# A perceiver layer on one core: halves in the expert attention, a shorter scan path, and three smaller moves

## Chip, cores and metric

One core of one Trainium2 chip. The metric is the device time of one execution in microseconds (us). The engines are TensorE (PE; its weight loads are PEld), VectorE (DVE), ScalarE (ACT), GpSimd (POOL) and SyncE (SP), which only asks for transfers here. "L627" is line 627 of the kernel.

## The reference, cut to what matters

A layer over x (256 tokens of 512 channels) and a context of 25,088 rows, in float32.

```python
x = x + cross_attention(layernorm(x), ctx)           # 16 heads of 32, softmax over 25,088 keys
# second block, on u = layernorm(x)
y = rmsnorm(u, norm_w)
y_conv = conv1d(y, conv_w, width 3, per channel) + conv_b
y_ssm = scan over tokens: h = tanh(a) * h + b * y
s = u + y_conv + y_ssm
z = rmsnorm(s, mlp_norm_w)
x = x + s + (silu(z @ w_gate + b_gate) * (z @ w_up + b_up)) @ w_down + b_down
# third block, on v = layernorm(x): 16 experts of 64 channels
logits = normalize(v) @ normalize(sim) - sigmoid(gates)
mask = logits > 0; where none is, the two largest
rw = softmax(relu(logits) over mask)
q, k, v = sum over experts of rw * (v @ proj)        # 256 x 64 each
attn = softmax(causal(q k^T / 8)) v
x = x + sum over experts of (rw * attn) @ o_proj
```

## The kernel before

Float32 products are made as three products of rounded parts: high times high, high times low, low times high. A "split" is ScalarE rounding the high part (`..._hi`) and VectorE or GpSimd subtracting it (`..._lo`).

The instructions of each engine are written out by hand in the order in which that engine runs them; only the loop over key blocks is a loop. Engines are held together by semaphores (`wait_ge`, `then_inc`); a waiting instruction holds up everything behind it on its engine.

**Opening.** TensorE makes queries, then in `begin` the keys (K0 to K3) and values (V0 to V3) of the first block of 512 keys with `project`: 12 products each, 4 over the channel tiles for each of (weight high, context high), (weight low, context high), (weight high, context low). Between them come sample scores (S), from which VectorE takes maxima; TensorE turns them, ScalarE negates them (`neg_max`, L1046), and SyncE sends them by way of DRAM (L412, L414) into a row of the query stack. In SyncE's order these two transfers stand between the two halves of the key stacking (`stack_keys`, 12 transfers each). The first scores (L656) wait for the second of them (`max_placed`) and for the last value (`v_done`).

**Loop.** 49 blocks: TensorE projects the next block (L624, L627), makes scores (L656) and weighted sums (L668); ScalarE makes exponentials; VectorE adds them.

**Second block.** After the output projection (L776) a branch that isn't taken (`general_path`) is jumped over. VectorE makes y0 and z (L1398). TensorE runs `idle_products` (L583: ones times ones, two matmuls each), turns y0 (L819) and z (L826). ScalarE copies the turned y (L1135), scales it into `drive` (L1139) and `conv` (L1141); VectorE scans `drive` into `state` (L1405), adds the left and right taps to `conv` (L1409, L1413); TensorE adds `state` to the bank that holds z; VectorE adds `conv` into `xinT` (L1418). ScalarE rounds it times the norm's weight (`zz_hi`), VectorE makes `zz_lo`. Then TensorE runs the f loop over 16 hidden tiles of 128 (gate and up products L882, down products L860, two tiles later). The norm's root is applied to the products (L1440), so the squares (`sum_squares`, L839) are summed behind f = 0, and VectorE's first L1440 waits for them.

**Third block.** TensorE turns z3 (L899), makes logits (L909) and six items of 24 products (L952): queries, keys, values, each for the two halves of the tokens. VectorE splits weights (`lo_part`, L1367), makes the routing weights (L1499 to L1529; the two largest by comparing all 16 x 16 pairs), and for each item weighs (L1541) and adds up (L1546). Scores of all 256 x 256 are copied by ScalarE, masked by GpSimd (L573), exponentiated, turned, multiplied with the values; VectorE normalises and mixes (L1557), TensorE turns (L975), the result is split (L1200, L1563), and 48 output products (L986) and an add (L1568) end the kernel.

Of the kernel before, what the change touches and what calls it, by code (L numbers as in the profile page):

```python
# [21 lines left out]
F32 = mybir.dt.float32  # L22
# [5 lines left out]
P = 128  # L28
# [27 lines left out]
PROJ_BANK = [0, 6, 2, 0, 6, 0]  # L56
# [42 lines left out]
def perceiver_layer(nc, x_d, ctx_d, wq_d, wk_d, wv_d, wo_d, rows_d, small_d, wgate_d, wup_d, wdown_d, wproj_d, oproj_d,  # L99
                    out_d):  # L100
    with ExitStack() as es:
# [23 lines left out]
        before = sb(es, "before", [P, EXPERTS, EXPERTS], F32)  # L125
# [99 lines left out]
        def down_chunk(w, ch):  # L225
# [17 lines left out]
        sc = free[:, 3968:4480].rearrange("p (t k) -> p t k", t=QT)  # L243
        pr = free[:, 4480:4992].rearrange("p (t k) -> p t k", t=QT)
        prT = free[:, 4992:5504].rearrange("p (k q) -> p k q", k=QT)
        att = free[:, 5504:5632].rearrange("p (t d) -> p t d", t=QT)
# [3 lines left out]
        ahead, equal = (free[:, at:at + QT * EXPERTS * EXPERTS].rearrange("p (t e f) -> p t e f", t=QT, e=EXPERTS)  # L250
                        for at in (4480, 7680))
# [33 lines left out]
        class Run:  # L285
# [13 lines left out]
            def sums(self, b):  # L299
# [22 lines left out]
         escores_scaled, pr_ready, prT_copied) = (sem(n) for n in (  # L322
             "var_rooted", "squared", "msq_rooted", "gate_done", "z3T_copied", "gated_exp",
             "qkT_copied", "escores_scaled", "pr_ready", "prT_copied"))
        masked = sem("masked")
        before_set = sem("before_set")
# [48 lines left out]
        def _(sp):  # L375
# [31 lines left out]
            def move(r):  # L407
# [88 lines left out]
        def _(pool):  # L496
# [43 lines left out]
            with general_path(pool):  # L540
# [21 lines left out]
                for ch in range(2):  # L562
# [4 lines left out]
            pool.memset(before[:, :, :], 1.0).then_inc(before_set, 1)  # L567
            pool.wait_ge(before_set, 1)
            pool.affine_select(out=before[:, :, :], in_=before[:, :, :], compare_op=ALU.is_ge, fill=0.0, base=-1,
                               pattern=[[1, EXPERTS], [-1, EXPERTS]], channel_multiplier=0).then_inc(before_set, 1)  # L570

            pool.wait_ge(escores_scaled, 1)
            pool.affine_select(out=sc, in_=sc, compare_op=ALU.is_ge, fill=LOWEST, base=0,  # L573
                               pattern=[[P, QT], [-1, T]], channel_multiplier=1).then_inc(masked, 1)
# [3 lines left out]
        def _(pe):  # L578
# [40 lines left out]
            def project(r, b, kind, n, bank):  # L619
# [208 lines left out]
            for c in range(CT):  # L828
                pe.wait_ge(scanned, c + 1)
                pe.matmul(ps[:, c, 0:T], ident[:, :], state[:, c, :], start=False, stop=True, skip_group_check=True  # L830
                          ).then_inc(z_turned, 1)

            idle_products(24, 5)

            def sum_squares():

                for c in range(CT):
# [772 lines left out]
```

## Time and profile before

| | |
|---|---|
| median of 3 runs | 2033.81 us (2033.80 to 2035.13) |
| the profiled execution | 2034.29 us, of which the span of the trace 2032.5 us |
| mean granted TensorE clock | 0.998 of full speed (2.4 GHz) |
| opening, to the first score | 0 to 46.83 us |
| loop over the key blocks | to about 1855 us |
| second block | from 1866.62 us (first add of the projection) to 1963.43 us |
| third block | from there to 2032.5 us |

In a row of the timeline stand the start, the busy time and then engine, line, operation, tile written and tiles read, shapes, how many instructions were merged, and in brackets the idle time ahead with what ended it ("issue": nothing that the profile shows). Times of merged instructions are a sum.

### The profile page before, as it was taken

The numbers are of one execution on the slowest core, as the hardware profiler recorded it, in microseconds if no ns is written. First come the engines' busy times: TensorE is split into PE (matmuls) and PEld (weight loads), VectorE is DVE, ScalarE is ACT, GpSimd is POOL, SyncE is SP. The second block draws the span as 40 slices with busy tenths as digits, with TensorE's granted clock in tenths as the row PEclk, the third lists the DMA queues.
The fourth block names the chain that finished last, engine by engine and source line by source line (L and its number), as shares of the span: only waits on it lengthen the run. The fifth ranks groups of instructions, "written<-read, shape, count | busy, mean of one in ns | idle before, by whom it ended". The sixth has DMA issues, their size and how long they took to land.

```text
span 2032.5 us, 41080 instructions
## 1 busy us (share of the span) xinstructions
PE 2011.1 (99%) x15315; PEld 1607.8 (79%) x15315; DVE 1473.5 (72%) x1570; ACT 1072.6 (53%) x1279; POOL 18.8 (1%) x23
## 2 busy tenths in 40 slices
PE   9999999999999999999999999999999999998999
PEld 7787787778777877787787778777877787785997
DVE  6777777777777777777777777777777777775776
ACT  4555555555555555555555555555555555554551
POOL 1000000000000000000000000000000000001000
PEclk9999999999999999999999999999999999999999
DMA  7445445444444454454444544544544445437230
GB/s 213 117 115 132 98 101 134 111 109 110 114 121 99 111 134 100 100 130 114 110 107 114 124 99 107 134 104 103 124 114 115 102 114 129 98 84 252 82 135 11
DMA packets 112809, 234.83 MB, mean 116 GB/s; under 512 B 20129, under 2 KB 21889, under 8 KB 106497
## 3 DMA queue, kind: packets, MB, share of 16 engines
q1 hardware_dynamic: 112770, 234.32, 46.4%
q8 instruction: 23, 0.38, 0.1%
q14 instruction: 16, 0.13, 0.0%
HBM read 77.95 MB, written 0.54 MB: 39 GB/s over the span
## 4 chain that ended last, share of the span: by engine, by line
PE 96%; DVE 2%; ACT 1%; issue 1%; DMA 1%; SPq 0%; POOLq 0%; ACTq 0%; DVEq 0%
PE ps L627 26%; PE ps L624 26%; PE ps L656 19%; PE ps L668 17%; PE ps L882 2%; PE ps L860 1%; PE ps L583 1%; PE ps L986 1%; DMA arena<-in_wk 1%; DVE wdown L1546 0%; PE ps L776 0%; DVE wdown L1541 0%; DVE wup_r L1367 0%; PE ps L642 0%; ACT arena L1028 0%
## 5 line engine op out<-in xcount | busy, mean ns | idle before, releaser
L1272 DVE TENSOR_TENSOR arena<-arena 128x1024 f32<-128x1024 f32 x392 | 480.5, 1226 | 387.4 <-ACT arena L1028 366.7
L1028 ACT ACTIVATE arena<-ps 128x1024 f32<-128x1024 f32 x392 | 380.8, 1024 | 476.6 <-PE ps L656 395.8
L1272 DVE TENSOR_TENSOR arena<-arena,probs_high 128x1024 f32<-128x1024 f32 x390 | 477.8, 1225 | 58.0 <-ACT probs_high L1028 33.4
L656 PEld LDWEIGHTS ps<-q_stack,k_stack 97*128 97x128 f32 x3136 | 421.5, 191 | 69.3 <-issue 40.9
L656 PE MATMUL ps<-q_stack,k_stack 97*128 97x256 f32 x3136 | 450.7, 286 | 4.0 <-ACT arena L1028 2.0
L1028 ACT ACTIVATE probs_high<-ps 128x1024 f32<-128x1024 f32 x392 | 380.2, 1025 | 118.5 <-DVE arena L1272 78.9
L627 PE MATMUL ps<-ctx_high,w_split 128*128 128x512 f32 x1568 | 392.8, 393 | 1.9 <-DVE staging_r L1237 1.9
L624 PE MATMUL ps<-w_split,ctx_high 128*128 128x512 f32 x1568 | 392.9, 393 | 0.0
L627 PEld LDWEIGHTS ps<-ctx_high,w_split 128*128 128x128 f32 x1568 | 282.3, 189 | 52.7 <-issue 2.3
L624 PEld LDWEIGHTS ps<-w_split,ctx_high 128*128 128x128 f32 x1568 | 281.9, 189 | 50.5
L1035 ACT ACTIVATE k_split<-ps,small 128x512 fp32r<-128x512 f32 x196 | 135.1, 690 | 239.7 <-PE ps L627 239.6
L624 PE MATMUL ps<-w_split,staging_r 128*128 128x512 f32 x784 | 209.6, 389 | 0.0
L627 PE MATMUL ps<-staging_r,w_split 128*128 128x512 f32 x784 | 209.5, 389 | 0.0
L668 PE MATMUL ps<-arena 128*32 128x256 f32 x3136 | 191.0, 385 | 0.0
L668 PE MATMUL ps<-probs_high,arena 128*32 128x256 f32 x3136 | 187.1, 379 | 0.0
L1257 DVE SCALAR_TENSOR_TENSOR k_split<-ps,small,k_split 128x512 fp32r<-128x512 f32 x196 | 147.0, 750 | 41.7 <-ACT k_split L1035 41.7
L624 PEld LDWEIGHTS ps<-w_split,staging_r 128*128 128x128 f32 x784 | 147.2, 188 | 30.6
L627 PEld LDWEIGHTS ps<-staging_r,w_split 128*128 128x128 f32 x784 | 147.2, 188 | 30.5
L668 PEld LDWEIGHTS ps<-arena 128*32 128x32 f32 x3136 | 92.6, 110 | 85.4 <-issue 35.2
L668 PEld LDWEIGHTS ps<-probs_high,arena 128*32 128x32 f32 x3136 | 102.1, 110 | 67.1 <-ACT probs_high L1028 0.2
L1264 DVE TENSOR_TENSOR arena<-ps,rows 128x512 f32<-128x512 f32 x196 | 134.2, 685 | 5.6 <-PE ps L624 5.6
L1299 DVE TENSOR_TENSOR staging_r<-staging,ctx_high 128x512 fp32r<-128x512 f32 x188 | 128.2, 682 | 0.0
(227 smaller groups left out, 775.7 us busy)
## 6 DMA issues: line engine op xcount, KB each, us to landing
k_stack<-k_split SPq DMA_DIRECT2D x1176, 128.0 KB, 2.5
staging<-in_ctx SPq DMA_DIRECT2D x49, 1024.0 KB, 5.5
wup<-in_wup SPq DMA_DIRECT2D x2, 2048.0 KB, 11.9
wup<-in_wproj SPq DMA_DIRECT2D x2, 2048.0 KB, 10.8
wgate<-in_wgate SPq DMA_DIRECT2D x1, 3072.0 KB, 15.9
wdown<-in_wdown SPq DMA_DIRECT2D x1, 3072.0 KB, 23.9
wgate<-in_wproj SPq DMA_DIRECT2D x1, 2048.0 KB, 8.8
oproj<-in_oproj SPq DMA_DIRECT2D x1, 2048.0 KB, 14.6
```

The lines of the kernel that those rows point to most:

```text
L583: pe.matmul(ps[:, bank, 0:P], ones[:, :], ones[:, :], start=True, stop=True)
L624: mm = pe.matmul(ps[:, bank, :], context(b, s)[:, c, n * P:(n + 1) * P], w_sb[:, 2 + w, c, :], start=(i == 0), stop=(i == len(terms) - 1))
L627: mm = pe.matmul(ps[:, bank, :], w_sb[:, w, c, n * P:(n + 1) * P], context(b, s)[:, c, :], start=(i == 0), stop=(i == len(terms) - 1))
L656: mm = pe.matmul(ps[:, 2 * (s % 2) + j // 2, (j % 2) * T:(j % 2 + 1) * T], stk[0:STACK, HG * g + j, kt * P:(kt + 1) * P], q_stk[0:STACK, H ...
L668: mm = pe.matmul(ps[j * DH:(j + 1) * DH, 4 + g // 2, (g % 2) * T:(g % 2 + 1) * T], v_sb[:, b[1], kt, (HG * g + j) * DH:(HG * g + j + 1) * DH],
L882: mm = pe.matmul(ps[:, 4 + f % 2, half * T:(half + 1) * T], w[:, c, at:at + P], z_part[:, c, :], start=(i == 0 and c == 0), stop=(i == 2 a ...
L1028: act.activation(probs(s), ps[:, 2 * (s % 2):2 * (s % 2) + 2, :], ACT.Exp, scale=SCALE).then_inc(exp_done, 1)
L1035: act.activation(k_sb[:, 0, g, :], ps[:, bank, :], ACT.Identity, bias=par("b_k")[:, g:g + 1]).then_inc(kh_done, 1)
L1257: v.scalar_tensor_tensor(k_sb[:, 1, g, :], ps[:, bank, :], par("b_k")[:, g:g + 1], k_sb[:, 0, g, :].bitcast(F32), ALU.add, ALU.subtract).t ...
L1264: v.tensor_tensor(v_sb[:, b[1], kt, :], ps[:, bank, :], rows[:, 0, :], ALU.add).then_inc(v_done, 1)
L1272: v.tensor_tensor(acc[:, HG * g:HG * (g + 1), :], acc[:, HG * g:HG * (g + 1), :], probs(s), ALU.add).then_inc(summed, 1)
L1299: v.tensor_tensor(context(b, 1)[:, c], staging[:, b[1], c], context(b, 0)[:, c].bitcast(F32), ALU.subtract).then_inc(ctx_lo_done, 1)
```

## The change

Opening: `begin` waits for the high context parts only; in K0 a wait for the low parts stands at the ninth product. ScalarE asks for the two transfers of the maxima, the first behind L1046, the second behind its next instruction.

Second block: the idle products ahead of the turns of y0 and behind the z products go away. ScalarE scales `drive` straight from the bank and copies y behind it. The taps are added to `state`, and TensorE adds `conv` and then `state` to the bank. ScalarE rounds `zz_hi` from the bank, then copies `xinT`, then squares. VectorE makes the gate's first low weights behind the taps, adds the four squares in two steps, and one product sums them. In f the order of the six products changes, and the gate's low weights are waited for at the fourth.

Third block: z3 is turned, rounded and split by half of the tokens; 12 and 4 idle products remain of 24, 8, 10 and 12. ScalarE's root comes behind these copies, its split of the output weights ahead of the routing's exponential. The two largest are found by two maxima with a countdown against ties. The items come in the order queries, keys, values of the first half, then of the second. Scores of the first half are 128 x 128; the mask is added by a product with `causal`, written by GpSimd early. The soft-max is read from the bank, the mix's weights take in the normalisation, mix and output go by half, and the pieces are put between products of other work. GpSimd makes the output weights' low part, which VectorE made, once the first item has been weighed.

The core of the diff (plain renames and declarations left out):

```diff
-PROJ_BANK = [0, 6, 2, 0, 6, 0]
+PROJ_BANK = [0, 6, 2, 0, 6, 2]
+ORDER = [(0, 0), (1, 0), (2, 0), (0, 1), (1, 1), (2, 1)]
...
-                sp.wait_ge(max_negated, r.before + 1)
-                sp.dma_start(max_dram, neg_max[:, :].bitcast(F32)).then_inc(max_stored, 16)
-                sp.wait_ge(max_stored, 16 * (r.before + 1))
-                sp.dma_start(q_stk[3 * DH:STACK, :, :].bitcast(F32),
-                             max_dram.rearrange("(o h t) q -> o h (t q)", o=1, t=QT)).then_inc(max_placed, 16)
...
+            for e in range(EXPERTS):
+                pool.memset(countdown[:, :, e:e + 1], float(EXPERTS - e)).then_inc(countdown_set, 1)
+            pool.wait_ge(proj_used, 1)
+            pool.wait_ge(hi_done["oproj"], 1)
+            for half in range(2):
+                part = slice(half * ET // 2, (half + 1) * ET // 2)
+                pool.tensor_tensor(oproj_lo[:, part, :], oproj[:, part, :], oproj_hi[:, part, :].bitcast(F32),
+                                   ALU.subtract).then_inc(lo_done["oproj"], 1)
...
+                    if lows is not None and i == 2 * CT:
+                        pe.wait_ge(ctx_lo_done, lows)
...
-                pe.wait_ge(ctx_lo_done, CT * (r.past + 1))
+                pe.wait_ge(ctx_hi_done, CT * (r.past + 1))
...
-            idle_products(20, 5)
...
             for c in range(CT):
-                pe.wait_ge(scanned, c + 1)
+                pe.wait_ge(y_scaled, CT + c + 1)
+                pe.matmul(ps[:, c, 0:T], ident[:, :], conv[:, c, :], start=False, stop=False, skip_group_check=True)
+            for c in range(CT):
+                pe.wait_ge(right_added, c + 1)
                 pe.matmul(ps[:, c, 0:T], ident[:, :], state[:, c, :], start=False, stop=True, skip_group_check=True
                           ).then_inc(z_turned, 1)
-            idle_products(24, 5)
...
+                pe.wait_ge(squares_added, 2)
+                pe.matmul(ps[:, 0, 0:T], ones[:, :], squares[:, 0, :], start=True, stop=True).then_inc(sums_made, 1)
...
+                for i, (half, w, z_part) in enumerate(((0, g_hi, zz_hi), (1, u_hi, zz_hi), (1, u_lo, zz_hi),
+                                                       (0, g_lo, zz_hi), (0, g_hi, zz_lo), (1, u_hi, zz_lo))):
+                    if i == 3 and f % CF == 0:
+                        pe.wait_ge(lo_done["wgate"], ch + 1)
+                    if i == 4 and f == 0:
+                        pe.wait_ge(zz_lo_done, CT)
...
-            idle_products(24, 5)
-            pe.wait_ge(z3_ready, QT)
+            idle_products(12, 5)
             for t in range(QT):
+                pe.wait_ge(z3_ready, t + 1)
                 for c in range(CT):
+                    mm = pe.transpose(ps[:, 2 + t, c * P:(c + 1) * P], z3[:, t, c * P:(c + 1) * P], ident[:, :])
+                mm.then_inc(z3_turned, 1)
+                if t == 0:
+                    idle_products(4, 5)
...
+            for i, (w, t) in enumerate(ORDER):
+                if i == 2:
+                    pe.wait_ge(z3T_copied, QT)
+                if i >= 3:
+                    pe.wait_ge(proj_used, i - 2)
+                if i == 1:
+                    turn_logits()
+                if i == 4:
+                    turn_queries(0)
+                for half in range(2):
+                    if i == 4 and half == 1:
+                        expert_scores(0)
+                    if i == 5:
+                        if half == 0:
+                            turn_exps(0)
+                        else:
+                            attend_experts(0)
...
+                        if n == 2:
+                            pe.wait_ge(z3_lo_done, t + 1)
+                            if i == 5 and half == 1:
+                                turn_queries(1)
+                                turn_mixed(0, 0)
+                                turn_mixed(0, 1)
...
+            expert_scores(1)
...
+                    if i == 1 and t == 0:
+                        turn_exps(1)
                     if i == 2:
+                        if t == 0:
+                            attend_experts(1)
...
+                        if i == 2 and t == 0 and e == 5:
+                            turn_mixed(1, 0)
+                        if i == 0 and e % 4 == 0:
+                            pe.wait_ge(mix_hi_done, 2 * t + e // 4 + 1)
...
+                        act.wait_ge(max_negated, r.before + 1)
+                        act.dma_start(max_dram, neg_max[:, :].bitcast(F32)).then_inc(max_stored, 16)
                 act.activation(fewcol[:, 7, 0:1], ones[:, 0:1], ACT.Exp)
+                act.wait_ge(max_stored, 16 * (r.before + 1))
+                act.dma_start(q_stk[3 * DH:STACK, :, :].bitcast(F32),
+                              max_dram.rearrange("(o h t) q -> o h (t q)", o=1, t=QT)).then_inc(max_placed, 16)
...
+            for c in range(CT):
+                act.activation(drive[:, c, :], ps[:, 6 + c // 2, (c % 2) * T:(c % 2 + 1) * T], ACT.Copy,
+                               scale=taps[:, c, 3:4]).then_inc(y_scaled, 1)
             act.activation(yT, ps[:, 6:8, :], ACT.Copy).then_inc(yT_copied, 1)
...
+            for c in range(CT):
+                act.wait_ge(z_turned, c + 1)
+                act.activation(zz_hi[:, c, :], ps[:, c, 0:T], ACT.Copy, scale=par("mlp_w")[:, c:c + 1]
+                               ).then_inc(zz_hi_done, 1)
+            act.activation(xinT, ps[:, 0:CT, 0:T], ACT.Copy).then_inc(xin_ready, 1)
...
             for c in range(CT):
+                v.wait_ge(scanned, c + 1)
+                v.scalar_tensor_tensor(state[:, c, 1:T], yT[:, c, 0:T - 1], taps[:, c, 0:1], state[:, c, 1:T], ALU.mult,
                                        ALU.add).then_inc(left_added, 1)
...
+            for n in (2, 1):
+                v.wait_ge(squared, CT)
+                if n == 1:
+                    v.wait_ge(squares_added, 1)
+                v.tensor_tensor(squares[:, 0:n, :], squares[:, 0:n, :], squares[:, n:2 * n, :], ALU.add
+                                ).then_inc(squares_added, 1)
...
+            for i, (w, t) in enumerate(ORDER[:5]):
+                v.wait_ge(proj_made, i + 1)
+                weigh(i, t, slice(0, EXPERTS)).then_inc(proj_used, 1)
+                v.wait_ge(proj_used, i + 1)
+                add_up(qkv[:, w, t, :], i, slice(0, EXPERTS)).then_inc(qkv_ready, 1)
+                if i == 3:
+                    row_maximum(0)
+            out_weights(0)
+            mix(0)
+            v.wait_ge(last_half_made, 1)
+            chained(weigh(5, 1, slice(0, HE)))
+            chained(add_up(first_sum, 5, slice(0, HE)))
+            v.wait_ge(last_half_made, 2)
+            chained(weigh(5, 1, slice(HE, EXPERTS)))
+            row_maximum(1)
+            mix_low(0)
+            chained(add_up(qkv[:, 2, 1, :], 5, slice(HE, EXPERTS)))
```

## Rows read from the trace of the kernel before

**Rows 1.** The page: busy time by engine, and the chain that ended last.
```profile
PE 2011.1 (99%) x15315; PEld 1607.8 (79%) x15315; DVE 1473.5 (72%) x1570; ACT 1072.6 (53%) x1279; POOL 18.8 (1%) x23
...
PE 96%; DVE 2%; ACT 1%; issue 1%; DMA 1%; SPq 0%; POOLq 0%; ACTq 0%; DVEq 0%
```

**Rows 2.** The timeline of the opening.
```profile
15.45 2.19 ACT L1007 ACTIVATE ctx_high<-staging 128x512 fp32r<-128x512 f32 x4 [0.64 <-DMA staging<-in_ctx]
17.05 2.49 DVE L1237 TENSOR_TENSOR staging_r<-staging,ctx_high 128x512 fp32r<-128x512 f32 x4
...
19.68 2.07 PE L627 MATMUL ps<-ctx_high,w_split 128*128 128x512 f32 x8 [1.94 <-DVE staging_r L1237]
...
31.07 1.22 DVE L1283 TENSOR_REDUCE maxima<-ps 128x8 f32<-128x1024 f32 x1
...
31.61 1.90 PE L642 MATMUL ps<-k_split,early_r 128*128 128x128 f32 x16
...
40.17 0.27 ACT L1046 ACTIVATE neg_max<-ps 32x128 fp32r<-32x128 f32 x1 [7.15 <-PE ps L681]
...
42.63 0.59 SPq L412 DMA_DIRECT2D max_dram<-neg_max  x1
...
44.60 0.28 SPq L414 DMA_DIRECT2D q_stack<-max_dram  x1
...
45.65 0.69 DVE L1264 TENSOR_TENSOR arena<-ps,rows 128x512 f32<-128x512 f32 x1 [2.03 <-PE ps L624]
...
46.83 1.19 PE L656 MATMUL ps<-q_stack,k_stack 97*128 97x256 f32 x8 [1.23 <-DVE arena L1264]
```

**Rows 3.** The timeline of the second block, ahead of the f loop.
```profile
1869.96 1.72 PE L583 MATMUL ps<-ones 128*128 128x128 f32 x13 [1.61 <-issue]
...
1870.86 1.00 DVE L1398 TENSOR_SCALAR early<-early,mv,scales 128x512 f32<-128x512 f32 x2
...
1875.46 4.59 PE L583 MATMUL ps<-ones 128*128 128x128 f32 x27 [3.79 <-issue]
...
1879.89 1.04 PE L819 MATMUL ps<-ident,early 128*128 128x128 f32 x8
...
1882.64 2.44 DVE L1405 TENSOR_TENSOR_SCAN early<-decay,early 128x256 f32<-128x256 f32 x4 [7.66 <-ACT early L1139]
...
1886.55 1.67 DVE L1413 SCALAR_TENSOR_TENSOR early<-staging,taps,early 128x255 f32<-128x255 f32 x4
...
1893.91 1.89 PE L839 MATMUL ps<-early,ones 128*128 128x256 f32 x8
...
1898.54 0.69 DVE L1440 TENSOR_TENSOR x_sb<-ps,arena 128x512 f32<-128x512 f32 x1
```

**Rows 4.** Stretches of 1 us: busy by engine, PEclk, DMA share, GB/s.
```profile
1875.00:1876.00 1.00, 0.54 (x3) 0.53 (x3) 0.00 (x0) 0.00 (x0) 0.00 (x0) 0.53 1.06 442
...
1878.00:1879.00 1.00, 1.00 (x8) 1.00 (x8) 0.00 (x0) 0.00 (x0) 0.00 (x0) 0.76 0.97 383
```

**Rows 5.** The timeline where GpSimd splits weights beside VectorE.
```profile
1857.26 9.01 POOL L534 TENSOR_TENSOR wup_r<-wup,arena_r 128x2048 fp32r<-128x2048 f32 x2 [1826.72 <-ACT arena_r L1075]
...
1861.47 1.26 DVE L1323 TENSOR_TENSOR early<-ps,early 128x256 f32<-128x256 f32 x3
```

**Rows 6.** The timeline of the third block.
```profile
1963.43 5.52 PE L583 MATMUL ps<-ones 128*128 128x128 f32 x48
...
1979.52 0.18 DVE L1499 TENSOR_TENSOR route<-ps,scales 128x32 f32<-128x32 f32 x1
...
1986.54 1.23 DVE L1541 TENSOR_TENSOR wdown<-ps,route 128x1024 f32<-128x1024 f32 x1
...
1989.71 1.22 DVE L1541 TENSOR_TENSOR wdown<-ps,route 128x1024 f32<-128x1024 f32 x1
...
2018.19 2.06 PE L986 MATMUL ps<-staging_r,wdown_r 128*128 128x512 f32 x8 [0.33 <-ACT wdown_r L1200]
...
2029.36 0.69 DVE L1568 TENSOR_TENSOR early<-ps,early 128x512 f32<-128x512 f32 x1 [4.75 <-PE ps L986]
```

More of the change, by code:

```diff
@@ L1204, in _ @@
+            for half in range(2):
+                mix_hi_part(1, half)
         @block.vector
@@ L1470, in _ @@
                 chained(v.bn_aggr(mv[:, t, :], stats[:, t, :]))
-            for t in range(QT):
                 v.tensor_scalar(z3[:, t, :], x2[:, t, :], mv[:, t, 0:1], None, ALU.subtract).then_inc(z3_ready, 1)
@@ L1514, in _ @@
-            chained(v.tensor_tensor(ahead, other, own, ALU.is_gt))
-            chained(v.tensor_tensor(equal, other, own, ALU.is_equal))
-            v.wait_ge(before_set, 2)
-            chained(v.tensor_tensor(equal, equal, before.rearrange("p (o e) f -> p o e f", o=1).to_broadcast(each), ALU.mult))
-            chained(v.tensor_tensor(ahead, ahead, equal, ALU.add))
-            chained(v.tensor_reduce(chosen, ahead, AX_X, ALU.add))
-            chained(v.tensor_scalar(chosen, chosen, 2.0, None, ALU.is_lt))
+            chained(v.tensor_scalar(fewcol[:, 2, :], fewcol[:, 0, :], 0.0, None, ALU.is_le))
@@ L1561, in _, with weigh @@
-            for t in range(QT):
-                v.wait_ge(mix_hi_done, t + 1)
-                v.tensor_tensor(mix_lo[:, :, t * P:(t + 1) * P], ps[:, (0, 6)[t]:(0, 6)[t] + 2, :].rearrange(
-                    "p b (e q) -> p (b e) q", q=P), mix_hi[:, :, t * P:(t + 1) * P].bitcast(F32), ALU.subtract
-                    ).then_inc(mix_lo_done, 1)
+            HE = EXPERTS // 2
+            def weigh(i, t, experts):
+                n = experts.stop - experts.start
+                bank = PROJ_BANK[i] + experts.start // HE
+                return v.tensor_tensor(weighted[:, i % 2, experts.start * EH:experts.stop * EH].rearrange(
+                    "p (e d) -> p e d", e=n), ps[:, bank:bank + n // HE, :].rearrange("p b (e d) -> p (b e) d", d=EH),
+                    in_weights[:, t, experts].rearrange("p (e o) -> p e o", o=1).to_broadcast([P, n, EH]), ALU.mult)
@@ new lines, in add_up, with row_maximum @@
+            def add_up(dst, i, experts):
+                return v.tensor_reduce(dst, weighted[:, i % 2, experts.start * EH:experts.stop * EH].rearrange(
+                    "p (e d) -> p d e", d=EH), AX_X, ALU.add)
+            def row_maximum(t):
+                v.wait_ge(escores_made, t + 1)
+                chained(v.tensor_reduce(fewcol[:, 6, t:t + 1], ps[:, 4 + t, 0:(t + 1) * P], AX_X, ALU.max))
+                v.tensor_scalar(fewcol[:, 4, t:t + 1], fewcol[:, 6, t:t + 1], -(float(EH) ** -0.5), None, ALU.mult
+                                ).then_inc(rowmax_ready, 1)
@@ new lines, in out_weights, with mix @@
+            def out_weights(t):
+                v.wait_ge(pr_ready, t + 1)
+                chained(v.reciprocal(fewcol[:, 7, t:t + 1], fewcol[:, 5, t:t + 1]))
+                chained(v.tensor_scalar(route[:, 4, t, :], weights[:, t, :], fewcol[:, 7, t:t + 1], None, ALU.mult))
+            def mix(t):
+                v.wait_ge(attended, t + 1)
+                at = 2 * P * (1 - t)
+                for half in range(2):
+                    experts = slice(half * HE, (half + 1) * HE)
+                    v.tensor_tensor(mixed[:, t, half * HE * EH:(half + 1) * HE * EH].rearrange("p (e d) -> p e d", e=HE),
+                                    ps[:, 4 + t, at:at + EH].rearrange("p (o d) -> p o d", o=1).to_broadcast([P, HE, EH]),
+                                    route[:, 4, t, experts].rearrange("p (e o) -> p e o", o=1).to_broadcast([P, HE, EH]),
+                                    ALU.mult).then_inc(mixed_ready, 1)
```

326 lines of the change are left out of this document (144 added, 182 removed).

## The prediction

> **What bounds the kernel now.** I read the page first: TensorE is busy for 99% of the span and carries 96% of the chain that ended last [rows 1]. That chain lies almost wholly in the loop over the 49 key blocks, which the diff doesn't touch, so what can move lies ahead of the loop (0 to 46.83 us) and behind it (from about 1855 us). A busy TensorE says little behind the loop, where L583 multiplies ones by ones to bridge waits. So I read the timeline of both ends and looked, at each hand-over, for what came last. In the opening it is ScalarE, VectorE and one DMA [rows 2]; between the attentions an instruction fetch and then a scan that passes through four engines [rows 3]; in the expert part VectorE, and then a serial chain of soft-max, mix and output product [rows 6]. The profiled execution took 2034.29 us, a span of 2032.5 and 1.79 around it; the median of the three runs, 2033.81, is 0.48 lower. The gains are read in the profiled span and taken off the median. 0.2% is 4.1 us, about what a measurement of this kernel can tell from no change.
>
> **Part 1, the opening.** K0 now needs only the context's high parts. ScalarE has them at 15.45 + 2.19 = 17.64; today K0 starts at 19.68, released by the low parts [rows 2]. It may start 1.9 us earlier. Its ninth product then comes at about 19.7, when the low parts (17.05 + 2.49 = 19.54) are there, so the new wait, behind which K0's last four products and all later TensorE work are queued, costs nothing. Little of the 1.9 is kept: the third group of sample scores waits for the first maxima, 31.07 + 1.22 = 32.29 on VectorE, whose queue doesn't move, and it runs today from the middle of 31.61 to 33.51, 32.56. I keep 0.2.
>
> The transfers of the maxima leave SyncE's queue, where they stand behind twelve stacking transfers. They are asked for at 42.63 and 44.60, 1.97 apart. The first score starts at 46.83. The profile names VectorE's last value as its releaser, but that is done at 45.65 + 0.69 = 46.34; the second transfer, by the 1.97 of the first, lands at 46.6, so I take it for the true one. ScalarE has the maxima at 40.17 + 0.27 = 40.44, and can ask for the second at about 42.5: landed by 44.6. ScalarE's cost of asking is not in the trace. SyncE's was 0.59 and 0.28, and ScalarE has nothing else to do until the first scores, which hides it; without that cover it would be 0.9. The key stacking behind it on SyncE starts some 2 us earlier, and nobody waits for it yet. I keep 0.4. Part 1 gives 0.6; the bounds are 0 and 2.3 (all of 1.9 and 0.4).
>
> **Part 2, scan, convolution, gating.** Today 20 idle products (40 matmuls) stand ahead of the turns of y0. y0 is ready at 1870.86 + 1.00 = 1871.86 but turned from 1879.89 to 1880.93: the idle matmuls stop at 1871.68 and go on at 1875.46, for "issue", that is, released by nothing that the profile shows [rows 3]. This is the first stretch of code behind the jump over the untaken branch, and 8 MB of weights keep the DMA engines full then, so I take the stall for code that arrives late. 13 matmuls and their loads ran ahead of it. Without idle products the 8 turns are the first of these and fit: they end at about 1873.3 (1.04 at the full clock, some more for a slow second half). The stall then hits the turns of z. The clock granted from 1875 on was 0.53, behind 3.79 us without work, and 0.76 from 1878 on [rows 4]; 27 matmuls took 4.59 there, where 48 take 5.52 [rows 6]: a slow start costs 1.5.
>
> From the turned y, ScalarE now scales the drives straight from the bank, where it copied y for 1.02 us first. The scan started 1.71 behind the turn and starts 0.75 behind it, at 1874.05. Scan, left taps and right taps took from 1882.64 to 1886.55 + 1.67 = 1888.22, so they end 5.6 later, at 1879.65. TensorE has 16 z matmuls (1.95 today), 8 for conv, which are new, and 8 for state, 0.236 each by the sums of squares (1.89 for 8): 5.7 us, or 7.2 with the slow start, so 1875.46 + 7.2 = 1882.65. TensorE is last. The idle products behind z ran while TensorE waited, and go without a cost but the clock's (rival D). ScalarE rounds the last channel tile and the gating starts at 1883.3. The gate's low weights, moved behind the taps (2.29, to 1881.95, wanted now at the fourth of the six products of f), are hidden under the turns of z; uncovered they cost 2.29. The low z parts wait for ScalarE's copy (1.02), then take 1.67: 1886.0, where TensorE stalls 0.8 us. What sets the loop is the root: two adds of squares (0.69 and 0.42) to 1887.2, the sum by 2 matmuls in place of 8 to 1887.8, and from there as today from 1895.80 to the first scaling at 1898.54, 2.74: 1890.5, 8.0 ahead. From then on order and waits of the f loop are the old ones, so all 8.0 arrive. With no stall the state follows the taps (1880.2): 10.7. With the stall ahead of the y turns: 6.8.
>
> The rows show that a gap lowers the clock [rows 4]. The Trainium skill, TensorE: Matmul & The Clock Gate, "What's actually happening", says that the clock is granted by how busy the array has been, which speaks against taking idle products away. An estimate by that rule, with all of z, conv and state at the low level: 11.4 us instead of 7.2, and 3.8 instead of 8.0.
>
> **Part 3, the experts.** Times are those of the old trace, so that part 2 counts once. The idle matmuls from 1963.43 fall from 48 to 24 [rows 6], and with turns by half the first expert product comes 3 us earlier. That gains nothing: VectorE has the same weight splits of 2.29 ahead of the routing, and ScalarE's root and its table load now stand behind four copies of 0.7. I find the routing's start at 1979.9, 0.4 later. It takes 7.02 today, from 1979.52 to 1986.54: 16 small instructions and five over 512 elements (0.72 each), so 0.214 a small one. Now it is 26 small ones, 5.6, to 1985.5.
>
> An item (weigh, add up) takes 3.17, by 1986.54 and 1989.71. Today six of them, two output splits and the mask's wait follow on VectorE. Five take 15.85, and the first row maximum 0.45: 2001.8. Then TensorE bounds, at 0.2265 a product (48 from 2018.19 to 2029.06, 0.3 ahead of the last add). Item 3 starts when its bank is free, 1986.7, and takes 5.45: 1992.2; item 4 with turns and scores 1998.5; then it waits for the first half's exponentials (item 3 on VectorE 1998.2, its maximum 0.45, ScalarE 0.6) until 1999.2. Item 5 with exponentials, attention and mix turned in between ends at 2006.5, the second half's scores at 2007.2. The first output half takes 5.45, with 1.0 of turns and 0.5 of waits: 2014.2; the second 5.45: 2019.6 where it was 2029.06. Of 9.4 I keep 9.0, for hand-overs. GpSimd takes over the output splits, 4.53 each by its own row [rows 5], from 1986.7 to 1995.8; they are wanted at 2007.2, so 11.4 us cover them, and late they would cost 4.53 each. Its 18 small writes ahead fall where it idles (18.8 us busy in all [rows 1]) and cost nothing. Bounds: 4.5, if each of a dozen new hand-overs costs 0.4; 11, if none does and the routing isn't late.
>
> **The sum:** 0.6 + 8.0 + 9.0 = 17.6; 2033.81 - 17.6 = 2016.2.
>
> **Rivals.**
> A. The code arrives in time: 2.7 more, 2013.5. The diff removes many instructions just there. Against it: the DMA engines are as full at that time as before.
> B. The expert part is bound by hand-overs: 4.5 less, 2020.7. For it: the halves pass through four engines, and each engine's queue is in order; against it: TensorE has products to fill with.
> C. GpSimd's subtractions hold VectorE up: 9.06 on VectorE's items, 2025.3. Against it: VectorE's normalisations (L1323) run beside GpSimd's splits at 0.42 each [rows 5]. The Trainium skill, Perfetto Trace Analysis, Optimizing Scalar/DVE Operations, warns that the two share a read port, so work passed between them may gain nothing. No row shows them in each other's way.
> D. Slower: TensorE, without idle products, stays at 1.2 GHz in the f loop. That loop runs 64.9 us from 1898.54 to 1963.43, bound by TensorE, and would take twice that, 64.9 more: 2081. It decides once more than 43 us run slow (half of that is 17.6 + 4.1). Against it: behind the gap the clock came back during the idle matmuls [rows 4].
> E. The gains don't arrive (another stall of late code in each part): within 4.1 of 2033.8.
>
> **How the numbers follow.** My forecast 0.60, A 0.14, B 0.13, C 0.07, D 0.03, E 0.03. The forecast's own range is 2014.5 to 2019. The range reaches from A with the best of part 3 (2012) to past B (2022.5) and leaves out C, D and E. Faster takes all but D and E: 0.94; same 0.03; slower 0.03.
>
> **What would show it.** K0 at 17.8, the first score at 46.2. The y turns ending ahead of a stall, scan 0.75 behind them, the first scaling near 1890. Routing of 5.6 us; no VectorE instruction longer beside GpSimd; the output products near 2007. Wrong would be a low clock beyond the first f, a stall at 1872 ahead of the turns, or TensorE waiting between the expert items.

## The result, and the profile after

The changed kernel takes 2013.76 us (median of 4 runs, 2010.8 to 2014.23), the kernel before 2034.19 beside it (2033.8 to 2035.13): a ratio of 0.9896, 95% interval 0.9879 to 0.9913, so 17.7 to 24.6 us faster. A second set of runs gave 2015.53 against 2034.39, 0.9904 (0.9888 to 0.9921). The forecast of 17.6 less lies just below the lower edge of the first interval and inside the second; the forecast time of 2016.2 is 2.4 and 0.7 above the two medians. The first median lies below the forecast's own range (2014.5 to 2019), at the time of rival A (2013.5), whose condition wasn't met; the second lies inside that range.

The profiled execution took 2013.5, a span of 2011.7, 20.8 less than before. The work falls into five stretches, each read from its first and last instruction:

| stretch | before | after | difference | forecast |
|---|---|---|---|---|
| opening, to the first score | 46.83 | 45.31 | -1.52 | -0.6 |
| key blocks, to the first reciprocal | 1810.70 | 1809.11 | -1.59 | 0 |
| from there to the first scaling | 41.01 | 33.15 | -7.86 | -8.0 |
| f loop, to the last down product | 64.89 | 64.91 | 0.02 | 0 |
| experts, to the end | 69.07 | 59.22 | -9.85 | -9.0 |

The page says as little of it as before [rows 1]: TensorE 99% busy, 96% of the chain.

```profile
PE 1994.2 (99%) x15154; PEld 1590.4 (79%) x15154; DVE 1468.7 (73%) x1582; ACT 1073.1 (53%) x1285; POOL 27.5 (1%) x40
...
PE 96%; DVE 3%; ACT 0%; issue 0%; POOL 0%; DVEq 0%; ACTq 0%; POOLq 0%
```

The timeline of the opening, which answers to [rows 2]:

```profile
13.89 2.19 ACT L1038 ACTIVATE ctx_high<-staging 128x512 fp32r<-128x512 f32 x4 [0.40 <-DMA staging<-in_ctx]
...
15.72 2.49 DVE L1288 TENSOR_TENSOR staging_r<-staging,ctx_high 128x512 fp32r<-128x512 f32 x4
...
16.57 1.91 ACT L1045 ACTIVATE w_split<-arena 128x2048 fp32r<-128x2048 f32 x1 [0.49 <-DMA arena<-in_wv]
...
18.49 2.19 PE L631 MATMUL ps<-ctx_high,w_split 128*128 128x512 f32 x8
...
29.57 1.22 DVE L1334 TENSOR_REDUCE maxima<-ps 128x8 f32<-128x1024 f32 x1
...
39.41 0.38 ACTq L1080 DMA_DIRECT2D max_dram<-neg_max  x1
...
42.37 0.47 ACTq L1083 DMA_DIRECT2D q_stack<-max_dram  x1
...
45.31 1.22 PE L660 MATMUL ps<-q_stack,k_stack 97*128 97x256 f32 x8 [0.78 <-DVE arena L1315]
```

K0 follows the q products without a gap, at 18.49 and not at the 17.8 that I named, and the context's low parts are done at 15.72 + 2.49 = 18.21, before it: here the old wait would have cost nothing. ScalarE asks for the two transfers in 0.38 and 0.47.

The timeline between the attentions [rows 3]:

```profile
1868.92 1.12 PE L823 MATMUL ps<-ident,early 128*128 128x128 f32 x8 [3.69 <-DVE early L1445]
...
1870.29 1.19 PE L830 MATMUL ps<-ident,arena 128*128 128x128 f32 x5 [0.25 <-DVE arena L1445]
1870.65 2.44 DVE L1450 TENSOR_TENSOR_SCAN early<-decay,early 128x256 f32<-128x256 f32 x4 [0.42 <-ACT early L1179]
...
1872.68 2.51 PE L830 MATMUL ps<-ident,arena 128*128 128x128 f32 x11 [1.20 <-issue]
...
1874.99 3.10 PE L834 MATMUL ps<-early,ident 128*128 128x256 f32 x8
...
1877.92 1.89 PE L837 MATMUL ps<-early,ident 128*128 128x256 f32 x8
...
1880.38 0.74 PE L886 MATMUL ps<-early_r,gate_hi 128*128 128x256 f32 x4 [0.56 <-ACT early_r L1188]
...
1883.00 0.74 PE L886 MATMUL ps<-early_r,gate_hi 128*128 128x256 f32 x4 [0.45 <-DVE early_r L1465]
...
1887.57 0.69 DVE L1490 TENSOR_TENSOR x_sb<-ps,arena 128x512 f32<-128x512 f32 x1
```

y is turned ahead of the stall; 5 of the 16 products of z are too, 13 in all, and the other 11 stand behind 1.20 of "issue". The convolution's eight products take 3.10, the state's eight 1.89: the clock. The same windows as [rows 4], busy by engine, then PEclk, DMA share and GB/s; 0.50 is 1.2 of 2.4 GHz:

```profile
1875.00:1876.00 1.00, 1.00 (x4) 0.82 (x4) 1.00 (x4) 0.00 (x0) 0.00 (x0) 0.50 1.07 393
...
1878.00:1879.00 1.00, 1.00 (x6) 0.87 (x5) 0.43 (x1) 0.45 (x2) 0.00 (x0) 1.00 1.03 389
```

The timeline of the experts [rows 6], with GpSimd's split beside VectorE's items [rows 5]:

```profile
1952.48 2.84 PE L585 MATMUL ps<-ones 128*128 128x128 f32 x24
...
1968.24 0.18 DVE L1549 TENSOR_TENSOR route<-ps,scales 128x32 f32<-128x32 f32 x1
...
1973.87 1.23 DVE L1587 TENSOR_TENSOR wdown<-ps,route 128x1024 f32<-128x1024 f32 x1
...
1975.13 2.01 DVE L1592 TENSOR_REDUCE wdown<-wdown 128x64 f32<-128x1024 f32 x1
1975.18 9.21 POOL L575 TENSOR_TENSOR gate_hi<-oproj,staging_r 128x2048 fp32r<-128x2048 f32 x2 [110.96 <-DVE wdown L1587]
1977.06 1.22 DVE L1587 TENSOR_TENSOR wdown<-ps,route 128x1024 f32<-128x1024 f32 x1
...
1995.67 2.08 PE L1015 MATMUL ps<-staging_r,wdown_r 128*128 128x512 f32 x8
...
2008.54 0.69 DVE L1647 TENSOR_TENSOR early<-ps,early 128x512 f32<-128x512 f32 x1 [3.58 <-PE ps L1015]
```

The routing takes 5.63, the items come 3.19 apart, and VectorE's instructions beside GpSimd are as long as without it.

### The profile page after: what moved, and what is told of

It is laid out like the page before. It is cut to its first block, busy times and chain, and to the rows that moved or that the text cites. A ratio compares the mean times of both kernels' runs of the same rounds, so it can differ in the third digit from the quotient of the medians.

```text
span 2011.7 us, 40798 instructions
## 1 busy us (share of the span) xinstructions
PE 1994.2 (99%) x15154; PEld 1590.4 (79%) x15154; DVE 1468.7 (73%) x1582; ACT 1073.1 (53%) x1285; POOL 27.5 (1%) x40
## 4 chain that ended last, share of the span: by engine, by line
PE 96%; DVE 3%; ACT 0%; issue 0%; POOL 0%; DVEq 0%; ACTq 0%; POOLq 0%
PE ps L628 27%; PE ps L631 27%; PE ps L660 19%; PE ps L672 17%; PE ps L886 2%; PE ps L861 1%; PE ps L585 1%; PE ps L1015 1%; DVE wup_r L1418 0%; DVE wdown L1592 0%; PE ps L617 0%; DVE arena L1323 0%; PE ps L991 0%; DVE wdown L1587 0%; PE ps L830 0%
```

## The experiments

Times of a kernel are medians, with the kernel before run beside it on the same chip.

**One part at a time.** The kernel before with the opening's edits alone:

```diff
-                pe.wait_ge(ctx_lo_done, CT * (r.past + 1))
+                pe.wait_ge(ctx_hi_done, CT * (r.past + 1))
...
+                    if lows is not None and i == 2 * CT:
+                        pe.wait_ge(ctx_lo_done, lows)
...
+                act.dma_start(max_dram, neg_max[:, :].bitcast(F32)).then_inc(max_stored, 16)
```

> The kernel before with the opening's two edits alone (K0's wait, ScalarE asking for the maxima). Forecast: 0.6 less, 2033.2 to 2033.6, not to be told from no change by the time; in the profile K0 starts when ScalarE's high parts and the q products are done and the first score follows VectorE's last value by under 0.1. Rival (the 1.5 by which the first score came earlier in the changed kernel's profile is all the edit's): first score at 45.3 again. If instead the landing of the first transfers sets it, the first score moves with the start of ScalarE's high parts, about 31.4 behind it.

2033.82 against 2034.93: 0.9997 (0.9988 to 1.0006), no difference that can be measured. K0 started at 17.38 and the first score at 45.88, not at 45.3: the rival falls. The first score came 0.12 behind VectorE's last value (45.76), a little more than expected, and 31.0 behind the start of ScalarE's high parts (14.87), not 31.4. The timeline shows why K0 doesn't matter:

```profile
17.38 2.20 PE L624 MATMUL ps<-ctx_high,w_split 128*128 128x512 f32 x8
...
17.52 1.92 ACT L1012 ACTIVATE w_split<-arena 128x2048 fp32r<-128x2048 f32 x1 [0.47 <-DMA arena<-in_wv]
...
26.92 1.11 PE L639 MATMUL ps<-k_split,early_r 128*128 128x128 f32 x8 [0.95 <-ACT k_split L1033]
...
31.89 1.08 PE L639 MATMUL ps<-k_split,early_r 128*128 128x128 f32 x8 [0.20 <-DVE maxima L1286]
```

K0 came 2.3 earlier than before, VectorE's last value 0.58: of the 1.7 that TensorE gave back, 0.95 and 0.20 are the waits for ScalarE and VectorE shown here. These two are paced by the landing of w_v: from the start of its split (17.52 here) to the first maxima it is 13.00 or 13.01 in this profile and in those of the kernel before, the changed kernel and the one with K0's wait as it was, below.

The kernel before with the edits between the attentions alone:

```diff
-            idle_products(20, 5)
...
-                act.activation(drive[:, c, :], yT[:, c, :], ACT.Copy, scale=taps[:, c, 3:4]).then_inc(y_scaled, 1)
+                act.activation(drive[:, c, :], ps[:, 6 + c // 2, (c % 2) * T:(c % 2 + 1) * T], ACT.Copy,
+                               scale=taps[:, c, 3:4]).then_inc(y_scaled, 1)
```

> The kernel before with the edits between the attentions alone (scan, convolution, gating, no idle products). Forecast: 7.9 less, about 2026, with the y turns ahead of the stall, a low clock from 1871 to 1878 and the f loop at the 64.9 it took. Rival (the gain needs the expert edits' smaller code, so that instructions arrive sooner): less than 6 gained, the stall ahead of the y turns. From the first reciprocal behind the loop to the first scaling 33.1 by the forecast, 35 or more by the rival.

2023.59: 0.9943 (0.9928 to 0.9959), 8.3 to 14.7 us, more than the 7.9 forecast. The stretch took 33.25 (33.1 forecast), the f loop 64.90, the stall (1.10) came behind the y turns: the steps hold, the rival falls. What the time has more probably lies in the old code, which took 41.01 in the execution that I read and longer in others (below).

The kernel before with the expert edits alone:

```diff
+ORDER = [(0, 0), (1, 0), (2, 0), (0, 1), (1, 1), (2, 1)]
...
-            idle_products(24, 5)
-            pe.wait_ge(z3_ready, QT)
+            idle_products(12, 5)
...
```

> The kernel before with the expert part's edits alone. Forecast: 9.4 to 9.9 less, about 2024.5; from the last down product to the end about 59.2, routing 5.6, items 3.19 apart. Rival (the halves' hand-overs cost more when the parts ahead run as before): 62 or more from the last down product to the end.

2024.8: 0.9952 (0.9937 to 0.9968). From the last down product to the end 59.20, so all 9.9 are the expert edits' own.

**K0's wait as it was**, in the changed kernel:

```diff
-                pe.wait_ge(ctx_hi_done, CT * (r.past + 1))
+                pe.wait_ge(ctx_lo_done, CT * (r.past + 1))
```

> The changed kernel with K0's wait as it was (all low parts ahead of its first product). Theory from the changed kernel's profile: K0 is then released by the low parts at most 0.3 later than by the q products, and the third group's wait for the maxima takes that up: first score within 0.3 of 45.3 if the first transfer lands as early, the time within 1 of the changed kernel's. Rival (what the forecast took, 1.9 at K0's start and 0.2 at the first score): K0 1.9 later, first score 0.2 or more later.

2015.28: 0.9900 (0.9885 to 0.9915). w_v's split began at 19.07, K0 at 19.47, the first score at 47.34, later by the landing. Where ScalarE asks for the maxima, the first score of all profiles is the later of two sums, the start of w_v's split plus 28.3 and K0 plus 26.8:

| kernel | w_v | K0 | +28.3 | +26.8 | first score |
|---|---|---|---|---|---|
| changed | 16.57 | 18.49 | 44.87 | 45.29 | 45.31 |
| opening alone | 17.52 | 17.38 | 45.82 | 44.18 | 45.88 |
| changed, again | 17.69 | 18.02 | 45.99 | 44.82 | 45.99 |
| K0 as before | 19.07 | 19.47 | 47.37 | 46.27 | 47.34 |

The others lie within 0.1 of it as well; the 26.8 is read from the first row, the only one that K0 sets. w_v's split began between 16.57 and 19.32 in the 14 profiles. In the first row K0 sets the end, but K0 waits for the q products and not for the context; in the others w_v sets it. So K0's edit is worth little: with the old wait K0 would have come at 19.13 in the opening alone (16.50 + 2.49 for the low parts, and the 0.14 that lay between them and K0 before) and at 19.32 in the changed kernel's second profile, the first score at 45.93 and 46.12 by the second sum, 0.05 and 0.13 later than it did. In the kernel before, the first score came 0.49 behind VectorE's last value (45.65 + 0.69 = 46.34); in the profiles where ScalarE asks it comes 0.05 behind, in the opening alone 0.12. So of the 1.52 the maxima's transfers are 0.44; the rest goes with the context and w_v, which landed 1.5 earlier.

**GpSimd beside the routing.** The changed kernel's GpSimd waits for the first weighted item; this one doesn't:

```diff
-            pool.wait_ge(proj_used, 1)
             pool.wait_ge(hi_done["oproj"], 1)
```

> The changed kernel without GpSimd's wait for the first weighted item: its two subtractions then begin as soon as ScalarE has the high part, at about 1967.8, and run beside the routing on VectorE. Theory (GpSimd doesn't hold VectorE up): routing 5.6 as before, the time that of the changed kernel within 0.5. Rival (two engines that read SBUF take turns): the routing's 26 small instructions and all up to 1977 stretch, by up to 9.2 in sum, and the end is later by as much as the routing is.

2023.03: 0.9944 (0.9927 to 0.9960). My theory fell, the rival was right. The timeline of VectorE and GpSimd in the routing:

```profile
1967.62 9.49 POOL L574 TENSOR_TENSOR gate_hi<-oproj,staging_r 128x2048 fp32r<-128x2048 f32 x2 [101.37 <-ACT staging_r L1151]
...
1968.05 0.18 DVE L1548 TENSOR_TENSOR route<-ps,scales 128x32 f32<-128x32 f32 x1
1968.27 4.38 DVE L1549 TENSOR_TENSOR route<-route,siggate 128x32 f32<-128x32 f32 x1
1972.68 4.47 DVE L1551 TENSOR_SCALAR route<-route 128x32 f32<-128x32 f32 x1
1977.18 0.19 DVE L1552 TENSOR_REDUCE fewcol<-route 128x2 f32<-128x32 f32 x1
...
1982.15 1.22 DVE L1586 TENSOR_TENSOR wdown<-ps,route 128x1024 f32<-128x1024 f32 x1
```

Two small instructions take 4.38 and 4.47 in place of 0.19 and 0.18: each stands until one of GpSimd's two ends. The one ahead, which reads one operand from PSUM, takes 0.18 as ever. The routing takes 14.1, and the expert part 68.60.

The same in 16 pieces (one run):

```diff
-            pool.wait_ge(proj_used, 1)
...
-            for half in range(2):
...
+            for e in range(ET):
+                for at in (slice(0, D // 2), slice(D // 2, D)):
+                    ins = pool.tensor_tensor(oproj_lo[:, e, at], oproj[:, e, at], oproj_hi[:, e, at].bitcast(F32),
+                                             ALU.subtract)
...
```

> The changed kernel with GpSimd's subtractions in 16 pieces of 128x256 and without the wait for the first weighted item, so that they run beside the routing. Theory (each GpSimd instruction keeps VectorE's instructions that read only SBUF, two operands or a scalar form, out until it ends, and in between one gets through): such VectorE instructions take about a piece each, 0.6, and one passes per piece; routing 10 to 12, where it was 14.1 with two pieces and 5.6 with none; reductions are not held. Rival (the two share the time): the small instructions take 0.3 to 0.4 each, all 26 alike, routing under 10.

2022.27. Routing 12.19, just above the theory's 10 to 12:

```profile
1968.66 11.44 POOL L574 TENSOR_TENSOR gate_hi<-oproj,staging_r 128x256 fp32r<-128x256 f32 x16 [102.16 <-ACT staging_r L1153]
...
1969.85 0.65 DVE L1553 TENSOR_SCALAR route<-route 128x32 f32<-128x32 f32 x1
1970.54 0.19 DVE L1554 TENSOR_REDUCE fewcol<-route 128x2 f32<-128x32 f32 x1
...
1974.04 0.65 DVE L1563 TENSOR_TENSOR wdown<-wdown,countdown 128x32 f32<-128x32 f32 x1
```

Instructions with two operands in SBUF, and scalar forms from SBUF to SBUF, take 0.42 to 0.77 while GpSimd runs; reductions take 0.19. GpSimd took 11.44 for the work that took 9.21; how much of that is the cost of 16 instructions and how much the sharing, no run tells. The Trainium skill, SBUF — State Buffer, Who interferes with whom, says that VectorE's second pair of ports is GpSimd's only one and a lock for a whole instruction, needed for a second SBUF input or a two-port mode, and not by reductions. These rows agree: 4.38 and 4.47 for the two kinds beside the two long instructions, 0.19 for the reductions beside the 16 pieces.

**The splits back on VectorE**, behind the third and fourth item:

```diff
-            pool.wait_ge(proj_used, 1)
-            pool.wait_ge(hi_done["oproj"], 1)
...
+                if i in (2, 3):
+                    part = slice((i - 2) * ET // 2, (i - 1) * ET // 2)
+                    lo_part("oproj", oproj_lo[:, part, :], oproj[:, part, :], oproj_hi[:, part, :], 1)
```

> The changed kernel with the output weights' low parts back on VectorE behind the third and fourth item, 2.3 each. Theory (VectorE's items set the expert part up to the last of them): 4.5 of the gain goes, 2018.3. Rival (TensorE's products set it, VectorE has slack): under 2 goes, 2013.8 to 2015.8.

2021.49: 0.9931 (0.9914 to 0.9947), more than the theory's 4.5. The expert part took 65.86, 6.6 more. VectorE was 4.2 late with the row maximum, and TensorE then waited 4.39 for the first half's exponentials, where it had waited 0.20:

```profile
1994.88 0.44 PE L931 MATMUL ps<-ident,wdown 128*128 128x128 f32 x1 [4.39 <-ACT wdown L1239]
...
1995.00:1997.00 2.00, 2.00 (x6) 1.61 (x7) 1.97 (x2) 0.28 (x1) 0.00 (x0) 0.50 0.00 0
```

Behind that wait the clock was 0.50 up to about 2000 (the window's PEclk), and 7.96 us of products took 10.38: 2.4 of the 6.6.

**The idle products back** ahead of the y turns:

```diff
+            idle_products(20, 5)
             for t in range(QT):
                 pe.wait_ge(y0_ready, t + 1)
```

> The changed kernel with the 20 idle products put back ahead of the turns of y. Theory (the stall is late code and strikes what stands behind the first dozen matmuls): the stall comes ahead of the y turns again, these end 6 to 8 later, the first scaling comes 5.9 later (1893.5), 2019.7. Rival (the stall comes from something else, and the idle products only raise the clock): the y turns stay at 1870, no low clock from 1871 to 1878, the first scaling up to 1.5 earlier.

2022.62: 0.9939 (0.9922 to 0.9955). The stall (4.18) is ahead of the y turns, these end 9.5 later counted from the first reciprocal, and the stretch takes 39.96. The theory's place is right, but the turns were to end 6 to 8 later, and the price of 5.9 was 6.8 against 33.15. The 27 products behind the stall took 5.92 at the low clock (0.50), where they had taken 4.59 before:

```profile
1876.09 5.92 PE L585 MATMUL ps<-ones 128*128 128x128 f32 x27 [4.18 <-issue]
1881.80 1.11 PE L824 MATMUL ps<-ident,early 128*128 128x128 f32 x8
```

In the eleven profiles that ask for all weights at once, the stall ends 17.9 to 18.3 behind the first reciprocal, whether the 13 matmuls that run ahead of it are idle ones or the 8 turns of y and 5 products of z. What stands behind the first 13 only waits.

That it waits for code was argued so far; the traces' DMA records show the fetch. On queue q8, whose kind is instruction, a packet of 16 KB starts 9.8 to 10.2 behind the first reciprocal in all these profiles and the next one 15.4 to 16.0; each takes about 1. The stall ends 1.4 to 1.7 behind the end of that second packet in all eleven (16.77 and 18.26 in the changed kernel). That the packet is TensorE's code no row says; it follows from this fixed distance, here and where the packet comes earlier, below.

**Late loads.** The two 3 MB loads wait for the turned y:

```diff
             for rest, (a, z) in enumerate(((0, 1), (1, CHUNKS))):
+                if rest == 1:
+                    sp.wait_ge(y_turned, 1)
```

> The changed kernel with the two large weight loads (3 MB each) asked for only when y is turned, so that the DMA engines are idle when the code behind the branch is fetched. Theory (the stall is an instruction fetch that queues behind weights): no stall of 1.2 at the turns of z, the convolution's products at full speed sooner, the first scaling 1 to 2.7 earlier, 2011 to 2012.7, if the later weights (ready by about 1886) hold nobody up. Rival (the fetch takes that long by itself, or the stall is none): the stall stays at 1.2 and the time within 0.5; if the weights come late, the f loop grows past 65.

2013.11: 0.9894 (0.9877 to 0.9910). The time is above the theory's 2011 to 2012.7 and not to be told from the changed kernel's. All 16 products of z run without a stall, the stretch takes 30.88, the f loop 64.91; the second packet of code starts 13.28 behind the first reciprocal:

```profile
1870.47 1.90 PE L825 MATMUL ps<-ident,early 128*128 128x128 f32 x8 [3.30 <-DVE early L1447]
...
1872.17 2.82 PE L832 MATMUL ps<-ident,arena 128*128 128x128 f32 x16
...
1875.58 2.18 PE L836 MATMUL ps<-early,ident 128*128 128x256 f32 x8 [0.59 <-ACT early L1186]
```

With the down projection's first MB held back as well, and 8 idle products:

```diff
+                if rest == 0:
+                    sp.wait_ge(y_turned, 1)
...
+            idle_products(8, 5)
```

> The changed kernel with all weight loads but the gate's first MB asked for only when y is turned (the 1 MB for the down projection too), and 8 idle products (16 matmuls) ahead of the turns of y. Theory (the second stall was late code behind weights, and the low clock came from the 4.5 in which TensorE waited for y): no stall, y turned in 1.04 and not 1.9, from the first reciprocal to the first scaling 30 or less, where the changed kernel took 30.9 to 33.3; 0.9 to 3 less than the changed kernel. Rival (the idle products start as late as the 20 did, and the y turns queue behind them): y turned later than 13 behind the reciprocal's end at the low clock, 31 or more.

2013.75: 0.9898 (0.9881 to 0.9914). The stretch took 31.79, and y was turned from 14.1 behind the reciprocal's end, as the rival said; but the clock stayed at 1.00, y was turned in 1.04, and what held the turns was a stall of 1.45 behind 13 idle matmuls, although the DMA engines moved no weights:

```profile
1870.00:1871.00 1.00, 0.23 (x3) 0.15 (x2) 1.00 (x4) 1.00 (x1) 0.00 (x0) 1.00 0.00 0
```

That is a window of 1 us, with nothing moved by DMA; the timeline:

```profile
1871.68 0.49 PE L587 MATMUL ps<-ones 128*128 128x128 f32 x3 [1.45 <-issue]
...
1872.01 1.04 PE L826 MATMUL ps<-ident,early 128*128 128x128 f32 x8
```

It ended 15.56 behind the first reciprocal, 2.3 to 2.8 sooner than beside the weights. The second packet of code started at 13.01 and ended at 14.06, 1.5 ahead of the stall's end. So part of the wait for code is the weights' share of the DMA engines (the packets start 3.2 apart here, 5.5 to 6.1 beside the weights), and part is there without them.

**The changed kernel again.**

> The changed kernel once more, as the measure for the run beside it. Theory (the same code falls into two cases, by the clock behind the stall and in the last key block): the first score 28.3 behind the start of w_v's split or 26.85 behind K0, whichever is later; the loop 1809.1 or 1810.3 to 1810.7; from the first reciprocal to the first scaling 30.9 or 33.2; the f loop 64.9; the expert part 59.2. Rival (the part between is set by the kernel's code alone): 33.15 again.

2015.53, as above. First score 45.99, loop 1810.34, 33.37 between, f loop 64.88, experts 59.22. This profile alone fits the rival too, but in the seven profiles that have this stretch of code unchanged it took 33.15, 33.25, 33.35, 33.37, 31.73, 30.97 and 30.93, by the clock behind the stall (back at 1.00 from 1875 and 1874 in the last two, from 1878 in the first).

**Fill in the last key block.** In 6 of the 13 profiles ahead of this one the key blocks took 1810.2 to 1810.7 instead of 1809.1: the clock is 0.50 from about 1836 to 1840 there, behind waits of 0.64, 0.18 and 0.20 for ScalarE that the other seven have too. Two idle products in the wait of 0.64, with the late loads:

```diff
+                                    if s % KT == 2:
+                                        idle_products(2, 6)
                                     scores(r, b, s)
```

> The changed kernel with the two 3 MB weight loads asked for only when y is turned, and two idle products (four matmuls) ahead of every third of four scores of the last key block, where TensorE waits 0.64 for ScalarE. Theory (the clock falls there in about half the executions because of those waits, which costs 1.2 to 1.65): no low clock ahead of 1860 in the profile, the loop 1809.1 in each, and with it a time of 2010 to 2012.5 and a narrower spread than the changed kernel's 2010.8 to 2016.5. Rival (the short waits of 0.18 that follow bring the clock down all the same, or the products come ahead of a wait that then is later): the loop 1810.3 or longer, the time as without them, 2012.4 to 2013.7.

2013.55: 0.9895 (0.9878 to 0.9911). The theory fell: the clock dropped all the same, and the loop took 1812.05, 1.4 to 1.8 more than the loops with the low clock and no filling.

```profile
1833.46 0.74 PE L662 MATMUL ps<-q_stack,k_stack 97*128 97x256 f32 x4 [0.19 <-ACT arena L1063]
...
1837.18 3.25 PE L674 MATMUL ps<-arena 128*32 128x256 f32 x32
```

The 32 products that take 1.93 at full speed take 3.25. Why some executions are spared stays open. None of the three versions with late loads is told from the changed kernel by its time. By the profile the stretch behind the loop is shortest with them (30.88 and 30.71 without idle products), 2.3 to 2.7 less than the 33.15 to 33.37 of the low clock, but at most 0.2 less than the 30.93 that the unchanged stretch took where the clock was back early.

## Why the forecast came out, step by step

**Opening, 0.6 forecast.** The maxima's 0.4 is there (0.44). K0's 0.2 is 0.05 to 0.13 by the sums above, and nothing in the profile of the result. I took the context's low parts as what holds the opening, from one execution in which they (19.68 + 26.8 = 46.5) and w_v (18.07 + 28.3 = 46.4) were level, and didn't see w_v behind the maxima that I named. K0's upper bound of 1.9 was never near.

**Scan, convolution, gating, 8.0 forecast, 7.86 measured.** The y turns went ahead of the stall, the stall onto z, TensorE was last with conv and state, the gating began at 1880.38 (3.11 later, on the clock of the old trace, 1883.49; forecast 1883.3), and the root set the loop. That the products then took 7.13 where I had put 7.2 is luck: I had put all 32 of them behind the stall and 1.5 for the low clock, but 5 of z ran ahead of it (0.6 less), and the 27 behind it paid about 2.0 (7.13 against 11 x 0.122 + 16 x 0.236 at the full clock). The size depended on luck on both sides as well: the old code took 41.01 in the execution that I read, but 42.40 and 42.59 in the other two profiles that have it, and the new one 30.9 to 33.4. The means differ by 9.6. Rival A's condition wasn't met, the stall was there (1.20). Without the stall the stretch took 30.88, 2.3 less, but with stalls of 0.73 and 1.05 it took 30.97 and 30.93 where the clock was back by 1875: what A priced is, by these profiles, the low clock behind the stall and not the stall itself.

The rule that I weighed from the Trainium skill, TensorE: Matmul & The Clock Gate, What's actually happening, has the clock granted by how busy the array has been, and by my estimate from it 3.8 would have been left. The trace agrees that the clock falls where TensorE stands: it had waited 3.69 for y (its weight loads 4.51), and the clock was 0.50 for what followed from 1871, most of z and of conv. But it was back for the state, and 7.86 was left.

**Experts, 9.0 forecast, 9.85 measured.** The sum of 9.4 was nearer than the 9.0 that I kept: hand-overs cost nothing but TensorE's 0.20. The routing began 0.33 earlier on the old clock (1979.19) and not 0.4 later. ScalarE's four copies took 0.60 each, not 0.7, which makes 0.4 of the 0.7 between; where the rest lies I can't tell. From there each time is within 0.7 of the forecast (output products 2006.6 for 2007.2). Rival B falls.

**Rival C** falls for this change, but my argument against it was weak. The row that I quoted [rows 5] is of an instruction that reads PSUM; so do the items, and their reductions read one operand. Begun 7.4 earlier, in the routing, the same GpSimd work costs 9.4. The wait that keeps GpSimd out of it is worth about as much as the whole expert part gained.

**Rivals D and E** fall: 64.91 for the f loop, the clock at 1.00 from 1878; and the gains of the two large parts arrived.

**What is left of 20.8**, 1.1 of the opening and 1.59 of the key blocks, isn't the change's: w_v's landing, and the low clock in the last block, which before's profile has and after's hasn't. The changed kernel's second profile has that low clock too, and the three with one part of the change hadn't.

## What to carry to other kernels

Before work goes to GpSimd, look at what VectorE runs at that time: two SBUF operands or a scalar form between SBUF tiles stand for whole GpSimd instructions, a PSUM operand or a reduction doesn't. Idle products ahead of a late instruction fetch use up the code that has come (13 matmuls here), so put the urgent work first; and where a stretch is waited out by TensorE, price the wait with the low clock behind it. Take a stretch from more than one execution before you trust tenths: here landings, 2.8 apart, moved the end of the opening by 2.3, and the clock moved two other stretches by 1.6 and 2.4.

## What was not expected of the hardware

Two GpSimd instructions of 4.98 and 4.55 held VectorE instructions of 0.19 and 0.18 for 4.38 and 4.47. A landing asked for at the same place came between 16.57 and 19.32. The late code let TensorE go on 17.9 to 18.3 behind the same instruction in eleven executions, whichever work it had ahead. And waits of 0.64, 0.18 and 0.20, the same in 13 executions, were followed by half the clock in 6 of them and by the full clock in the other 7.
